# Queries and keys of a 16-head attention projected and sent to HBM one and a half groups of heads sooner

**Profiler page.** The page is one execution under the profiler, slowest core; times in us unless marked ns, Lnnn a source line. Parts: engine busy times, 40 slices in busy tenths (PEclk is TensorE's granted clock), DMA queues, the critical chain, the costliest instruction groups (busy, mean ns, idle before and its releaser), DMA issues.

```text
span 1287.9 us, 16260 instructions
## 1 busy us (share of the span) xinstructions
PE 1015.6 (79%) x5748; PEld 795.9 (62%) x5748; DVE 738.1 (57%) x2003; ACT 425.0 (33%) x814; POOL 330.7 (26%) x253
## 2 busy tenths in 40 slices
PE   6788888877788944759696998999987786299993
PEld 5666777766577832434353444777766665289993
DVE  3456666444666616746565660566374556389881
ACT  2223222223222211535454553111313332266661
POOL 6002322133334000122221113000000023668774
PEclk8889999989899985858788766798998886599997
DMA  9240000001000023252524301000000013368764
GB/s 231 84 165 1 1 1 1 1 19 32 1 2 7 1 100 74 73 151 50 164 51 130 70 2 34 1 1 1 1 1 17 17 50 103 97 158 203 186 129 96
DMA packets 55738, 80.69 MB, mean 63 GB/s; under 512 B 7627, under 2 KB 33613, under 8 KB 55377
## 3 DMA queue, kind: packets, MB, share of 16 engines
q1 hardware_dynamic: 47472, 70.11, 18.4%
q0 software_dynamic: 8192, 9.65, 4.8%
HBM read 51.53 MB, written 31.93 MB: 65 GB/s over the span
## 4 chain that ended last, share of the span: by engine, by line
PE 45%; DVE 12%; issue 5%; DMA 4%; SPq 4%; ACT 3%; POOL 1%; POOLq 0%; DVEq 0%; ACTq 0%
PE ring L893 24%; PE s_bank L893 9%; PE pt_bank L893 5%; PE o_bank L893 4%; SPq L641 3%; DVE s_bank L1895 2%; DMA stacks<-stacked 1%; PE pt_bank L1335 1%; DVE xT_hl L1769 1%; DVE stats L1688 1%; DMA group<-stacks 1%; DVE hid_hl L1966 1%; PE ring L920 1%; POOL summed L874 1%; PE ring L1061 1%
## 5 line engine op out<-in xcount | busy, mean ns | idle before, releaser
L893 PE MATMUL ring<-wide_hl,hid_hl 128*128 128x256 f32 x1344 | 182.1, 295 | 29.1 <-DVE hid_hl L1966 22.7
L893 PEld LDWEIGHTS ring<-wide_hl,hid_hl 128*128 128x128 f32 x1344 | 173.0, 200 | 37.1 <-DVE hid_hl L1966 26.8
L1895 DVE CUSTOM_DVE_ANT_0 s_bank<-s_bank,causal 128x512 f32<-128x512 f32 (+3 forms) x256 | 121.3, 511 | 125.3 <-PE s_bank L893 125.1
L893 PE MATMUL s_bank<-group 48*128 48x512 f32 (+7 forms) x384 | 108.3, 450 | 76.7 <-issue 28.6
L893 PEld LDWEIGHTS s_bank<-group 48*128 48x128 f32 (+1 forms) x384 | 56.9, 224 | 129.1 <-DVE least L1895 50.0
L831 POOL TENSOR_SCALAR_AFFINE_SELECT weights<-weights 128x512 f32<-128x512 f32 x64 | 40.9, 651 | 313.7 <-ACT weights L1468 313.7
L807 POOL TENSOR_TENSOR xn<-xn,rows 128x1024 f32<-128x1024 f32 x12 | 45.9, 3828 | 288.8 <-DVE xn L1706 288.8
L893 PE MATMUL ring<-xT_hl,wide_hl 128*128 128x512 f32 x384 | 95.4, 408 | 3.2 <-DVE xT_hl L1769 3.2
L893 PEld LDWEIGHTS ring<-xT_hl,wide_hl 128*128 128x128 f32 x384 | 74.5, 196 | 21.7 <-DVE xT_hl L1769 3.7
L893 PE MATMUL ring<-xT_hl,proj_hl 128*128 128x512 f32 x240 | 76.2, 472 | 13.5 <-DVE xT_hl L1769 13.2
L1397 ACT ACTIVATE xT_hl<-ring 128x512 fp32r<-128x512 f32 x64 | 36.6, 596 | 148.7 <-PE ring L920 148.7
(11 more groups left out here) (239 smaller groups left out, 1991.1 us busy)
## 6 DMA issues: line engine op xcount, KB each, us to landing
qk<-in_w_rows SPq DMA_DIRECT2D x32, 512.0 KB, 4.2
stacks<-stacked SPq DMA_DIRECT2D x48, 256.0 KB
group<-stacks SPq DMA_DIRECT2D x64, 192.0 KB, 4.5
slots_x<-kvm SPq DMA_DIRECT2D x20, 256.0 KB, 4.4
probT<-slots_x SPq DMA_DIRECT2D x16, 260.0 KB, 3.6
fold_raw<-in_fold_w SPq DMA_DIRECT2D x2, 1024.0 KB, 6.7
vodd<-in_L_tok_wup SPq DMA_DIRECT2D x4, 512.0 KB, 7.5
vodd<-in_L_tok_wdown SPq DMA_DIRECT2D x4, 512.0 KB, 3.9
```

Of the source, the lines that this page charges most:

```text
L893: return pe.matmul(out, lhsT, rhs, start=start, stop=stop, **kw)
L1895: ins = dve.tensor_tensor_reduce(out=cells, in0=cells, in1=causal[:, T - w:T], scale=1.0, scalar=3.0e38, op0=ALU.add, op1=ALU.min, accum_o ...
```

**Starting point.**

| | us |
|---|---|
| median of 3 runs (lowest, highest) | 1289.53 (1286.99, 1289.85) |
| the profiled execution: its own time, its span | 1289.73, 1287.9 |
| busy over the span: PE, DVE, ACT, POOL | 1015.6, 738.1, 425.0, 330.7 |
| last feed-forward step, its end to the first head score | 466.19 to 490.06 |
| the heads steps, first score to the stretch of the next stage | 490 to about 800 |
| PE busy in 480 to 520, in 520 to 560, of 40 each | 15.92, 24.67 |
| granted clock of PE in 490.06 to 519.00, in 559.10 to 620.00 | 0.50, 0.78 |
| start of one `least_out` to the next in two neighbouring groups | 645.26 to 659.65 |
| the stacks' transfer in the chain of waits, after its last issue | 6.38 |

**Reference program.**

```python
def _L0_attn_ref(x, W_key, W_query, W_value, W_proj):
    B, T, C = (4, 512, 256)
    NUM_HEADS = 16
    ...
    def proj(W):
        return jnp.einsum('btc,oc->bto', x, W).reshape(b, t, h, hd).transpose(0, 2, 1, 3) * inv_sqrt_c
    k = proj(W_key)
    q = proj(W_query)
    v = proj(W_value)
    scores = jnp.einsum('bhqd,bhkd->bhqk', q, k) * hd ** (-0.5)
    causal = jnp.tril(jnp.ones((t, t), dtype=bool))
    scores = jnp.where(causal, scores, -jnp.inf)
    weight = jax.nn.softmax(scores, axis=-1)
    out = jnp.einsum('bhqk,bhkd->bhqd', weight, v)
    ...
h = h + _L0_attn_ref(_layernorm(h, axis=-1), ...)
```

**Patch.** Step 16's T0 and T1 are made between the last up products of step 15, and its q and k before step 15's down products instead of after them. Step 17's q and k are projected in the 21 fills ahead of step 16 (`LEAD_AT`), where before only its T0 and T1 were; for steps 18 and 19 they are projected in groups 2 and 3 of the step two before (`AHEAD_AT`) rather than in group 0 of the one before. SyncE's `stack_out` moves with them, two group tiles swap places, and `group_read` of the first two groups no longer waits for the end of step 15. The layer norm of step 17 moves from the 21 fills into the end of step 15, that of the others to earlier fills.

```diff
-KEY_AT = {(0, 0): "q0", (0, 2): "q1", (0, 8): "k0", (0, 10): "k1", (2, 8): "v0", (2, 10): "v1"}
+KEY_AT = {(0, 8): "v0", (0, 10): "v1"}
 LAST_AT = {(1, 1): "y0", (1, 2): "y1", (1, 8): "z0", (1, 10): "z1"}
-TURN_AT = {(3, 1): "T0", (3, 8): "T1"}
+AHEAD_AT = {(2, 1): "T0", (2, 3): "T1", (2, 8): "q0", (2, 10): "q1", (3, 0): "k0", (3, 2): "k1"}
+LEAD_AT = {2: "T0", 3: "T1", 6: "q0", 8: "q1", 10: "k0", 12: "k1"}
+LEAST_AT = 13
...
-    if (c, f) in TURN_AT and same_next(u):
-        out.append((u + 2, TURN_AT[c, f]))
+    if (c, f) in AHEAD_AT and same_next(u) and (stage_of(u + 2) == "heads" or AHEAD_AT[c, f][0] == "T"):
+        out.append((u + 2, AHEAD_AT[c, f]))
...
-        return ([] if same_last(u) else [(u + 1, "T0"), (u + 1, "T1")] + own("m0")) + inside + ([] if same_next(u) else own("n3", "y0", "y1", "z0", "z1"))
+        lead = [] if same_last(u) else [(u + 1, LEAD_AT[i]) for i in sorted(LEAD_AT)] + own("m0")
+        return lead + inside + ([] if same_next(u) else own("n3", "y0", "y1", "z0", "z1"))
+    if u == HEADS_FIRST - 1:
+        return own(*[f"up{m}" for m in range(6)]) + nxt[:1] + own("up6") + nxt[1:2] + own("up7") + nxt[2:6] + own("z0", "z1") + nxt[6:]
...
-NORM_PARTS = {(0, 6): 0, (1, 1): 1, (1, 4): 2, (1, 6): 3, (2, 1): 4, (2, 6): 5}
-ROOTS = {(0, 8): 0, (2, 3): 1}
-FIRST_PARTS = {1: 0, 4: 1, 6: 2, 8: 3, 9: 4, 11: 5}
+NORM_PARTS = {(0, 1): 0, (0, 5): 1, (0, 9): 2, (1, 0): 3, (1, 4): 4, (1, 9): 5}
+ROOTS = {(0, 3): 0, (1, 6): 1}
...
-            filled(sync, (HEADS_FIRST - 1, "z1"))
-            sync.wait_ge(odd_cleared, 2)
-            for x in range(GROUPS):
+            def ones_out(x):
+
                 for hh in range(2):
                     rows_ = groups[x][64 * hh + STACK:64 * hh + STACK + 2, 1, :, :].rearrange("p i t -> p (i t)")
                     sync.dma_start(rows_.bitcast(F32), vals[1][0:2, 0:2, :].rearrange("p k n -> p (k n)")).then_inc(ones_in, 16)
+
+            sync.wait_ge(odd_cleared, 2)
+            for x in range(2):
+                ones_out(x)
             stack_out(HEADS_FIRST)
-            for t in range(3):
+            for t in range(2):
                 group_read(t)
+            sync.wait_ge(hid_split, hidden_before(HEADS_FIRST))
+            ones_out(2)
+            group_read(2)
+            filled(sync, (HEADS_FIRST - 1, "z1"))
+            ones_out(3)
+            group_read(3)
             least_out(0)
+            stack_out(HEADS_FIRST + 1)
             for t in range(B * QUADS):
                 u, c = quad_of(t)
-                if c != 1 and t + 3 < B * QUADS:
+                if t and t + 3 < B * QUADS:
                     group_read(t + 3)
                 if t + 1 < B * QUADS:
                     least_out(t + 1)
-                if c == 0 and same_next(u):
-                    stack_out(u + 1)
-                if c == 1 and t + 3 < B * QUADS:
-                    group_read(t + 3)
+                if c == QUADS - 1 and stage_of(u + 2) == "heads":
+                    stack_out(u + 2)
                 if t in (0, 1, 2, 4):
                     load_chunk(LATE + min(t, 3))
...
+                        if u == HEADS_FIRST - 1 and m in (5, 6):
+                            project(u + 1, (u + 1, f"T{m - 5}"))
+                    nxt = prep_keys(u + 1)
+                    if u == HEADS_FIRST - 1:
+                        for key in nxt[2:6]:
+                            project(u + 1, key)
...
                 low(KF - 1)
+                if u == HEADS_FIRST - 1:
+                    for key in prep_keys(u + 1)[2:6]:
+                        take(u + 1, key)
+                    norm_part(u + 2, 0)
+                    residual(u, "xn", [0])
+                    for n in (1, 2, 3):
+                        norm_part(u + 2, n)
+                    residual(u, "xn", [1])
+                    norm_part(u + 2, 4)
+                    norm_part(u + 2, 5)
+                    return
```

More of the change, by code:

```diff
@@ L358, in tower_kernel @@
         probT = sb("probT", [P, 2, 4, T])
-        groups = [over("group0", "spare", [P, 2, 2, T], FR), over("group1", "probT", [P, 2, 2, T], FR),
-                  over("group2", "probT", [P, 2, 2, T], FR, skip=4 * T), over("group3", "hid_hl", [P, 2, 2, T], FR, skip=10 * T)]
+        groups = [over("group0", "spare", [P, 2, 2, T], FR), over("group1", "probT", [P, 2, 2, T], FR, skip=4 * T),
+                  over("group2", "probT", [P, 2, 2, T], FR), over("group3", "hid_hl", [P, 2, 2, T], FR, skip=10 * T)]
         scaled = over("scaled", "hid_hl", [P, TT, D], skip=14 * T)
@@ L1207, in _ @@
                             fill(None, i)
[L1208 to L1211, removed]
+                            if i in LEAD_AT:
+                                project(u + 1, (u + 1, LEAD_AT[i]))
+                            if i == LEAST_AT:
                                 heads_key((u, "m0"))
@@ L1255, in _ @@
                         ins.then_inc(ring_full, 1)
-                        for key in prep_keys(u + 1)[2:] if x else prep_keys(u + 1)[:2]:
+                        between = [] if u == HEADS_FIRST - 1 else nxt[:2]
+                        after_it = nxt[6:] if u == HEADS_FIRST - 1 else nxt[2:]
+                        for key in after_it if x else between:
                             project(u + 1, key)
@@ L1524, in _ @@
                     if not same_last(u):
[L1525 to L1528, removed]
+                        for i in sorted(LEAD_AT):
+                            take(u + 1, (u + 1, LEAD_AT[i]))
                         heads_key((u, "m0"))
@@ L1559, in _ @@
                             root(u + 2, 0)
-                    prep(u + 1)
+                        if m in (5, 6) and u == HEADS_FIRST - 1:
+                            take(u + 1, (u + 1, f"T{m - 5}"))
+                    if u == HEADS_FIRST - 1:
+                        for key in prep_keys(u + 1)[2:6]:
+                            take(u + 1, key)
+                        root(u + 2, 0)
+                        root(u + 2, 1)
+                        for key in prep_keys(u + 1)[6:]:
+                            take(u + 1, key)
+                    else:
+                        prep(u + 1)
                 elif s == "top1":
@@ L1940, in many_heads @@
                         scores_least(i)
[L1941 to L1946, removed]
+                        if i - 1 in LEAD_AT:
+                            take(u + 1, (u + 1, LEAD_AT[i - 1]))
+                        if i - 1 == LEAST_AT:
                             least_low((u, "m0"))
@@ L1981, in feed_forward @@
                         norm_part(u + 2, m // 2 - 2)
+                    if m in (6, 7) and u == HEADS_FIRST - 1:
+                        take(u + 1, (u + 1, f"T{m - 6}"))
                 low(KF - 1)
+                if u == HEADS_FIRST - 1:
+                    for key in prep_keys(u + 1)[2:6]:
+                        take(u + 1, key)
+                    norm_part(u + 2, 0)
[6 more added lines that the diff above has]
+                    return
                 if u == 4 * B - 2:
```

**Forecast.** The prediction took TensorE's four pauses in the heads steps, all waits for SyncE's queue, as what costs time: 1289.5 - 11 - 28.6 + 4 = 1254 us, then 1253 for less clock lost; 8 times in 10 between 1240 and 1267.

**Effect.** Faster: a run takes 1.1% less time than it did.

The changed kernel takes 1277.22 us (median of 20 executions, 1263.98 to 1288.99), the kernel before 1289.22 us in the same comparison; the ratio is 0.9894, 95% interval 0.9873 to 0.9915. In a second comparison it took 1276.11 us beside 1294.10, ratio 0.9869 (0.9830 to 0.9908). So it is 1 to 1.3% faster, 12 to 18 us, where 36 were forecast.

What follows compares the result with a forecast made beforehand.

Steps and rivals of the forecast that it cites:

- The queue as the cause of the three later standstills, and of the length of the first: Heads steps: TensorE's pauses of 23.87, 11.23, 9.64 and 7.74 us are each waits for SyncE's queue, not for an engine.
- step 16's round trip starts 12 us sooner, less 1 to 2 us, for 11 us gained: First pause, 23.87 us: stores of step 16's queries and keys start about 12 us sooner, less 1 to 2; some 13 remain.
- the hand-over: Step 15: VectorE must first turn out T1 behind its last copies, which takes 1 to 2 us off the sooner start.
- nearly all of 28.6 us of the other pauses comes back, less 1 to 2 us in each place: Later heads steps: most of 11.23 + 9.64 + 7.74 = 28.6 us returns, less 1 to 2 us in each of three places.
- the fills that are left cover what the stores delay: Later heads steps: stores and a group_read delay the next least_out a few us, within the 8 of 12 fills to spare.
- a pause gone is time gained, with nothing arising in its place: Heads steps: the sum takes 11 and 28.6 us of pauses off the kernel's time, with no term for new waits.
- fewer pauses would also lose less clock, 1 us gained: Whole kernel: fewer pauses should lose less of the granted clock, taking the forecast from 1254 to 1253 us.
- the 21 fills ahead lose 2 us by four projections at half clock: First 21 fills, granted clock 0.50: four projections now fall among them, an estimated 2 us lost.
- what the layer norm's leaving would give back: First 21 fills: the layer norm moves to VectorE's idle time in step 15, about paying back the projections' 2 us.
- strongest way to the other side: Step 17's stores delay least_out(1), takes hold up step 15's down products: about 1293 us; slower by over 0.2% had chance 0.04.

**Why the prediction was right in direction and too large.**

The forecast was 1253 us, 36 us faster; measured were 1277 us, 12 us faster (ratio 0.9894; 0.9869 when taken again). In the profiles the stretch from step 15 to the top-1 layer is 19.6 us shorter (17.0 in the second): 3.5 up to the first score, 3.5 in the 21 fills behind it, 9.0 from the second to the fourteenth transfer of minima and 3.7 behind that. The queue as the cause of the three later standstills, and of the length of the first, was read rightly, and its release is the main cause of the measured outcome: in the kernel before, the small transfers of row minima stood in SyncE's queue behind 14 us of stores, and TensorE waited 11.23, 9.64 and 7.74 us for them; with the stores issued behind them and earlier, those pauses are 2.59, 3.94 and 5.03 us. A kernel with the whole change except that step 16's T0, T1, q and k stayed in their old places took 1275.3 us beside 1290.4 of before (0.9863, interval 0.9782 to 0.9944), as much as the whole change. With step 16's early products and stores alone it took 1286.2 us beside 1290.4 (0.9975, interval 0.9946 to 1.0004), which is not clear of noise.

- **That step 16's round trip starts 12 us sooner, less 1 to 2 us, for 11 us gained: missed.** The pause did shrink by 11.2 us, from 23.87 to 12.63, and the round trip itself, from the first store to the first score, stayed (25.3 us, 25.5 before). But step 15, from its T0 to its last v product, grew from 42.3 to 50.0 us, so the first score came only 3.5 us sooner after that T0. TensorE waits 2.50 us ahead of T1, because T1's bank still holds T0, and 2.70 us ahead of q0, because T1 must first be drained. VectorE is not short of time there: it is busy 3.81 of the 12 us from 444 to 456. Its program puts the draining of T1 behind the copy of the last up product, for which it stood idle 3.96 us itself. From 444 to 456 us the granted clock is 0.60, where it was 1.00 in all of step 15 before; TensorE is busy 3.2 us longer in the step with the same products. The forecast counted the hand-over once, at 1 to 2 us, and put the clock's part at nothing; the step grew by 7.7 us.
- **That nearly all of 28.6 us of the other pauses comes back, less 1 to 2 us in each place: missed in size.** 11.6 us remain instead of 3 to 6, so 17.1 us of pause are gone and not about 24. The forecast let the fills that are left cover what the stores delay. They do not quite: the stores still hold back one transfer of minima per batch, in one case by 14.00 us of stores and then 3.23 us for a group_read ahead of it. That transfer went out some 7 us after it was ready, and its fill started at 598.57 where TensorE could have come to it at 594.63.
- **That a pause gone is time gained, with nothing arising in its place: failed.** From the second to the fourteenth transfer of minima 17.1 us of pause are gone, but the stretch is 9.0 us shorter (212.6 to 203.6), though it also lost part of its projections. Of the 8.1 us between, 5.2 are other idle time: TensorE's waits for VectorE grew from 8.4 to 17.1 us and those for ScalarE from 3.0 to 4.6, while 4.6 us of waits for transfers went. The forecast had no term for them, and what makes VectorE late there was not traced. The other 2.9 us are longer busy time. This step, the one on step 16's round trip and the one on the size of the remaining pauses cost the forecast 7 to 8 us each. Three profiles with the later steps' part of the change show 203.3 to 203.7 us, a fourth, with the first pause filled, 207.9, and two without that part 212.6 and 212.7.
- **That fewer pauses would also lose less clock, 1 us gained: wrong in sign.** Time at the lower of TensorE's two clocks (1.2 GHz, granted 0.50) in that stretch, from the second to the fourteenth transfer of minima, did not shrink with the pauses, it grew from 91 to 105 us; 29 us of it had been idle and cost no work, now 17 are, and 88 us of work run in it instead of 62. Over the whole stretch from step 15 to the next layer it is 191 us in both kernels, and TensorE is busy 285.8 us before and 295.4 after with the same work: 29 us of idle time turned into 20 us of gain, and the 9.6 us between are work that runs slower, 3.2 of them in step 15.
- **That the 21 fills ahead lose 2 us by four projections at half clock: missed to the good side.** They were expected to cost about what the layer norm's leaving would give back. With the layer norm gone from them and VectorE busy 13.5 us instead of 22.1, the time from the first score to the first transfer of minima fell from 25.0 to 19.7 us, at a clock of 0.72 instead of 0.50; how much of it is the one and how much the other was not separated. Only 3.5 us of it are left at the second one.

The forecast's strongest way to the other side, that each pause reappears elsewhere, did not come, but both of its mechanisms are there at a part of their size: the hand-over in step 15, and the second transfer of minima, due behind step 17's stores, which leaves a pause of 2.59 us.

What stays open is why the lower clock takes the same 191 us of this stretch with the pauses and with 28 us of them gone. That a pause brings it is not enough: with the first pause of the kernel before filled by 22 us of dense products at 1.00, which nobody reads, the fills behind it still ran at 0.55, and with the changed kernel's first pause filled the time was 1273.0 us (0.9857 of before, interval 0.9824 to 0.9891), hardly apart from the changed kernel's own ratio. It may play a part: behind the filled second pause of the kernel before, the work up to the sixth transfer of minima took 41.7 us at 0.84 instead of 45.4 at 0.70, but 43.5 at 0.75 in a kernel that left this pause as it was. That TensorE's light load brings it is not enough either: with one such product in each of the 192 fills the changed kernel took 1317.4 us, 40 us more, and still had 157 us at the lower clock instead of 191. The difference between the 20 us of the first profile and the 12 to 18 us of the medians was not traced further; executions of the changed kernel range over 25 us, and those with a lower mean clock are as a rule the longer ones (1263.98 us at 0.851, 1281.17 at 0.838).

**What to carry to other kernels.**

Where TensorE pauses at a lower granted clock, don't book the pause's length as the gain: look at how much low-clock time lies in the stretch, for it may stay and be filled with work that then runs slower (the same group of heads took 18.4 us at 0.78 instead of 14.7 at 1.00), and at the short waits for other engines, which can grow when the long pause is gone (here from 8.4 to 17.1 us for VectorE). A product moved ahead to start a transfer sooner pays for every hand-over that it brings forward, and an engine with idle time is no help if its program order puts the hand-over behind something late. In a queue shared by bulk stores and small urgent transfers, count what stands ahead of each urgent one after the move too, reads included.

**What was not expected of the hardware.**

- From step 15's T0 to the top-1 layer's gate the time at the lower clock level was 191, 191 and 191 us in the kernel before and two profiles of the changed one, 184 with step 16's early products alone and 195 with the rest of the change alone, with 95, 66, 67, 88 and 73 us of TensorE's idle time. With products that nobody reads put in it was 160, 174 and 157 us.
- TensorE was granted 0.50 through 20 us in which it was busy 20.00 us, and 0.55 in the 27 us that began 1 us behind 22 us of dense work at 1.00, with TensorE busy 15.1 of the 27.
- The same group of four heads took 14.73 us at 1.00 and 18.38 at 0.78, with 1.67 us of TensorE's idle time both times, so TensorE's clock sets the pace of these fills, in which VectorE is busy 11 us.
